# Mixture of experts after two attention layers: PSUM operands in the last merge of a sort, a later start of four products, three idle matrix products

**Profiler page.** One profiled execution on the slowest core, in us unless ns is written; L12 is line 12 of the kernel. 1 busy time (PEld: TensorE's weight loads), 2 busy tenths in 40 slices (PEclk: granted clock), 3 DMA queues, 4 the chain that ended last, 5 costly groups with the idle time before them and its releaser, 6 DMA issues. The chain is left out here.

```text
span 1245.4 us, 29480 instructions
## 1 busy us (share of the span) xinstructions
PE 1092.3 (88%) x11677; PEld 700.1 (56%) x11677; DVE 851.7 (68%) x1513; ACT 617.3 (50%) x1414; POOL 522.6 (42%) x453
## 2 busy tenths in 40 slices
PE   6799889899798879989787998976998989968898
PEld 4488644688534448744345854533665454444797
DVE  4788546788356877523896833588467589998555
ACT  2666445666334669633567923410564357844100
POOL 0676301667205985311796531023444037744100
PEclk9899999899999989999998999989899999988899
DMA  3200000200002210010220000000000011100001
GB/s 82 79 2 2 7 7 17 79 2 2 1 1 51 59 39 3 3 69 16 61 59 14 4 14 15 12 3 4 4 4 4 14 24 18 22 9 1 14 27 53
DMA packets 52791, 28.08 MB, mean 23 GB/s; under 512 B 35474, under 2 KB 46268, under 8 KB 52284
## 3 DMA queue, kind: packets, MB, share of 16 engines
q1 hardware_dynamic: 52668, 26.36, 8.6%
HBM read 17.17 MB, written 1.05 MB: 15 GB/s over the span
## 5 line engine op out<-in xcount | busy, mean ns | idle before, releaser
L359 POOL TENSOR_TENSOR A_pr<-A_pr,A_rs 128x1024 f32<-128x1024 f32 x64 | 121.2, 1895 | 56.7 <-DVE A_rs L426 56.6
L463 ACT ACTIVATE A_pr<-psb,A_nm 128x1024 f32<-128x1024 f32 x64 | 71.2, 1112 | 49.6 <-DVE A_nm L420 49.3
L416 DVE TENSOR_REDUCE A_mx<-psb 128x1 f32<-128x1024 f32 x64 | 78.1, 1220 | 8.7 <-PE psb L372 5.1
L1254 POOL TENSOR_TENSOR F_raw<-F_raw,F_rc 128x1024 f32<-128x1024 f32 x32 | 75.7, 2366 | 16.8 <-DVE F_raw L1324 16.3
L2068 PE MATMUL psb<-M_wd,M_gates 128*128 128x128 f32 x512 | 69.5, 279 | 0.0
L2004 PE MATMUL psb<-XL,M_wu 128*128 128x512 f32 x128 | 68.3, 616 | 1.2 <-ACT M_ST L2126 1.2
L2288 DVE TENSOR_TENSOR M_gates<-M_hall,psb 128x512 f32<-128x512 f32 x64 | 43.9, 688 | 36.0 <-PE psb L2063 35.9
L1107 POOL TENSOR_TENSOR A_KL<-A_kf,A_KH 128x512 fp32r<-128x512 f32 x16 | 22.0, 1377 | 109.1 <-ACT A_KH L1120 109.1
L1272 PE MATMUL psb<-F_wqkv,F_hst 128*128 128x512 f32 x128 | 62.3, 610 | 6.2 <-ACT F_hst L1335 4.5
L2007 PE MATMUL psb<-XL,M_wg 128*128 128x512 f32 x128 | 67.0, 605 | 0.0
L2068 PEld LDWEIGHTS psb<-M_wd,M_gates 128*128 128x128 f32 x512 | 64.0, 191 | 4.3 <-DVE M_gates L2288 2.5
(11 more groups left out here) (376 smaller groups left out, 2928.0 us busy)
## 6 DMA issues: line engine op xcount, KB each, us to landing
F_VS<-F_V SPq DMA_DIRECT2D x62, 128.0 KB, 2.3
F_raw<-in_c_xpos_dram SPq DMA_DIRECT2D x3, 1024.0 KB, 4.7
F_wqkv<-in_L_ffn_wqkv_dram SPq DMA_DIRECT2D x3, 768.0 KB, 7.0
A_w<-in_L_attn_w_dram SPq DMA_DIRECT2D x4, 256.0 KB, 3.5
M_wu<-in_L_ffn_Wup_dram SPq DMA_DIRECT2D x16, 64.0 KB, 2.1
M_wg<-in_L_ffn_Wgate_dram SPq DMA_DIRECT2D x16, 64.0 KB, 2.2
M_wd<-in_L_ffn_Wdown_dram SPq DMA_DIRECT2D x16, 64.0 KB, 1.8
M_sel<-in_c_select_dram SPq DMA_DIRECT2D x16, 64.0 KB, 1.9
```

Of the source, the lines that this page charges most:

```text
L359: pool.tensor_tensor(p, p, rs[:, u % 2:u % 2 + 1].broadcast_to([P, SEQ]), ALU.mult).then_inc(scaled, 1)
L416: dve.tensor_reduce(mx[:, u % 2:u % 2 + 1], sview(u), AX, ALU.max).then_inc(maxed, 1)
L463: act.activation(pr[:, u % NP, :], sview(u), ACT.Exp, bias=nm[:, u % 2:u % 2 + 1], scale=scale, accum_out=su[:, u % 2:u % 2 + 1]).then_inc ...
L1254: pool.tensor_tensor(rs[:, o, :], rs[:, o, :], rc[:, o, :], ALU.add).then_inc(unit, 1)
```

**Old kernel.**

| what | value |
|---|---|
| time, median of 3 (lowest to highest) | 1252.86 us (1250.28 to 1259.2) |
| the profiled execution: its time, its span | 1247.27 us, 1245.4 us |
| busy share of the span: PE, DVE, ACT, POOL | 88%, 68%, 50%, 42% |
| granted TensorE clock, 1080 to 1100 us, 1100 to 1120 us | 1.00, 0.79 |
| granted TensorE clock, 1120 to 1140 us, 1140 to 1160 us | 0.84, 0.76 |
| granted TensorE clock, 1160 to 1180 us, 1180 to 1220 us | 0.93, 1.00 |
| the last four products of GpSimd (L2169) | 8.67 us from 1146.77 us |

**Task.**

```python
def _grouped_routing_scores(router_scores):          # T = 2048 tokens, En = 64 experts
    order = jnp.argsort(-router_scores, axis=0)
    sorted_vals = jnp.take_along_axis(router_scores, order, axis=0)
    group_score = sorted_vals.reshape(Tq, G, En).sum(axis=1)      # G = 64, Tq = 32
    _, top_flat = jax.lax.top_k(group_score.reshape(-1), Tq * 16)
    ...
    fs = jnp.where(mask, router_scores, 0.0)
    return fs / (fs.sum(axis=-1, keepdims=True) + 1e-06)

fs = _grouped_routing_scores(softmax(xt @ Wr + br))
up = jnp.einsum('td,edh->teh', xt, Wup) + bup                     # H = 32 for each expert
gate = jnp.einsum('td,edh->teh', xt, Wgate) + bgate
h = jax.nn.silu(up) * gate * fs[:, :, None]
out = jnp.einsum('teh,ehd->td', h, Wdown) + fs @ bdown
```

**Change tried.** The merge of the sorted halves keeps one operand of each comparison in PSUM, in halves of 512, as the sort before it does. GpSimd waits for both parts of the choice before its last four products. VectorE runs two pairs of blocks, not one, before it waits for GpSimd's last product. TensorE runs three products, whose result nobody reads, behind the last units.

```diff
-            def step_views(i, low, high, next_low, next_high, c):
-                p, k = half_steps[i]
-                n = half_steps[i + 1][0] // 2 if k == 1 else k // 2
+            def next_bit(i):
+                p, k = half_steps[i]
+                return half_steps[i + 1][0] // 2 if k == 1 else k // 2
+
+            def step_views(k, n, mirror, low, high, next_low, next_high, c):
                 lo = low.rearrange("p (m c n) -> p m c n", c=2, n=n)[:, :, c, :]
                 hi = high.rearrange("p (m c n) -> p m c n", c=2, n=n)
-                hi = hi[:, :, 1 - c, ::-1] if k == p and k > 2 else hi[:, :, 1 - c, :] if k == p and k > 1 else hi[:, :, c, :]
+                hi = hi[:, :, c, :] if not mirror else hi[:, :, 1 - c, ::-1] if n > 1 else hi[:, :, 1 - c, :]
...
                     for u in range(NU - AFTER + 1, NU):
                         unit(u)
+                    for _ in range(3):
+                        pe.matmul(bank[3], fold[:], XL[:, 0:CH], start=True, stop=True)
                     pe.wait_ge(copied, NU)
...
                     for u in range(NU):
                         pool.wait_ge(copied, u + 1)
+                        if u == NU - AFTER:
+                            pool.wait_ge(chosen, 2)
                         pool.tensor_tensor(hall_of(u), hall_of(u), gate_of(u), ALU.mult).then_inc(joined, 1)
...
-                    step(dve.tensor_scalar(FAB[0:E, 0, :], runs[E:P, :], -1.0, None, ALU.mult))
-                    dve.tensor_tensor(FAB[0:E, 1, :], runs[0:E, :], FAB[0:E, 0, :], ALU.max)
-                    step(dve.tensor_tensor(FAB[E:P, 1, :], runs[0:E, :], FAB[0:E, 0, :], ALU.min))
-                    for i, k in enumerate(full_steps):
-                        lo, hi = views(FAB[:, 1 - i % 2, :], k)
-                        dlo, dhi = views(FAB[:, i % 2, :], k)
-                        dve.tensor_tensor(dlo, lo, hi, ALU.max)
-                        step(dve.tensor_tensor(dhi, lo, hi, ALU.min))
-                    ranked = FAB[:, 1 - len(full_steps) % 2, :].rearrange("p (q n) -> p q n", n=GROUP)
+                    step(dve.tensor_scalar(psb[0:E, 0:2, :].rearrange("p a n -> p (a n)"), runs[E:P, :], -1.0, None, ALU.mult))
+                    merged = [FAB[:, 0, 0:CH], FAB[:, 0, CH:SEQ]]
+                    for h, to in enumerate((merged[0], highs[0])):
+                        dve.tensor_tensor(to[0:E, :], runs[0:E, cs(h)], psb[0:E, h, :], ALU.max)
+                        step(dve.tensor_tensor(to[E:P, :], runs[0:E, cs(h)], psb[0:E, h, :], ALU.min))
+                    for i, k in enumerate(full_steps[:-1]):
+                        for c in range(2):
+                            lo, hi, dlo, dhi = step_views(k, k // 2, False, merged[i % 2], highs[i % 2], merged[1 - i % 2], highs[1 - i % 2], c)
+                            dve.tensor_tensor(dlo, lo, hi, ALU.max)
+                            last = dve.tensor_tensor(dhi, lo, hi, ALU.min)
+                        step(last)
+                    i = len(full_steps) - 1
+                    k = full_steps[-1]
+                    whole = FAB[:, 1, :].rearrange("p (m o k) -> p m o k", o=2, k=k)
+                    lo, hi = (v.rearrange("p (m k) -> p m k", k=k) for v in (merged[i % 2], highs[i % 2]))
+                    dve.tensor_tensor(whole[:, :, 0, :], lo, hi, ALU.max)
+                    step(dve.tensor_tensor(whole[:, :, 1, :], lo, hi, ALU.min))
+                    ranked = FAB[:, 1, :].rearrange("p (q n) -> p q n", n=GROUP)
...
-                    dve.wait_ge(joined, NU - SLOTS + 2)
+                    dve.wait_ge(joined, NU - AFTER)
                     pair(0, True)
+                    pair(1, False)
                     dve.wait_ge(joined, NU)
-                    with dve.Fori(1, PAIRS) as i:
+                    with dve.Fori(2, PAIRS) as i:
                         pair(i, False)
```

More of the change, by code:

```diff
@@ L2203, in _ @@
                             dve.wait_ge(compared, 4 * i + 1)
+                        p, k = half_steps[i]
                         for c in range(2):
-                            lo, hi, dlo, dhi = step_views(i, lows[i % 2], highs[i % 2], lows[1 - i % 2], highs[1 - i % 2], c)
+                            lo, hi, dlo, dhi = step_views(k, next_bit(i), k == p and k > 1, lows[i % 2], highs[i % 2], lows[1 - i % 2], highs[1 - i % 2], c)
                             dve.tensor_tensor(dlo, lo, hi, ALU.max).then_inc(compared, 1)
```

**After the run.** The kernel now needs 0.67% less time.

The kernel with the change took 1242.92 us (median of 7, 1240.21 to 1247.11), the kernel before 1251.76 us (median of 7, 1249.12 to 1259.2). The medians lie 8.8 us apart. The recorded ratio is 0.9933, with a 95% interval of 0.9904 to 0.9962: 8.4 us less, between 4.8 and 12.0.

What follows compares the result with a forecast made beforehand. The prediction took a serial VectorE chain of sorting, ranking and selecting as the bound, with TensorE mostly waiting. 6 + 1 + 3.5 - 0.7 + 1 = 10.8 us off 1252.86 gave 1242 or less, taken as 1241 us, range 1234 to 1249.

Steps and rivals of the forecast that it cites:

- The merge: From the negation to the group sums: VectorE's merge of the sorted halves takes 10.2 us, saving 6 us.
- the clock behind the merge: TensorE around the group sums: its shorter idle time may keep its clock up, saving 1 us more.
- The choice: VectorE's selection of scores: four 1024-wide operations run without GpSimd beside them, saving about 3.5 us.
- What is given back behind the choice: Subtractions after the scores are chosen: GpSimd's products slow them, giving back 0.7 us.
- The clock kept behind the choice: 32 base passes, 5.76 us before: idle products let them lose 1.5 us, less half a microsecond of waiting.
- The feared slower course: Downward loop: TensorE starts at lower clock, some 20 us nearly double, kernel about 1260 us; chance of over 1% slower 0.04.

**Why the prediction was right, and where its sum was off.**

**The main cause.** The time fell because the merge of the two sorted halves no longer has VectorE operations with both operands in SBUF, which took turns with GpSimd's products. The merge took 9.9 us in place of 16.2: 9.9 in each of the five traces with the new merge, 16.2 in both with the old one beside a working GpSimd. With the new merge alone the kernel took 0.9953 of the time before (0.9928 to 0.9977), about 5.9 us less (2.9 to 9.0), where the whole change took 8.4 less (4.8 to 12.0). That it is the meeting and not the form was shown by the old merge with GpSimd held idle: the same instructions took 9.2 us.

**The merge: right.** The prediction estimated 10.2 us from a 0.69 us comparison without GpSimd and a 0.42 us one with an operand in PSUM, and a gain of 6 us; it was 6.3. The Trainium skill (SBUF — State Buffer, section "Who interferes with whom") says that a VectorE instruction with two SBUF inputs contends with a GpSimd instruction that reads SBUF, and that one with at most one SBUF input does not, outside modes that use two ports, which copies can enter. The runs agree: 1.63 against 0.69 us for a 512-wide comparison, and copies of 64 x 8, which have one input in SBUF, waited too (1.2 us for one in place of 0.17).

**One microsecond for the clock behind the merge: half of it came, and not for certain.** The prediction took 1 us from TensorE's shorter idle time ahead of the transposes of the group sums. TensorE idled 2.24 us in place of 7.49, its transposes took 1.93 us in place of 3.65, and from their start to the end of the counting behind them it took 27.4 us in place of 29.0: 1.5 us won (27.4 to 29.1 us over the five traces with the new merge). Ahead of it 1.0 us was lost that the prediction had not seen: now that the merge ends early, GpSimd is still at work, and the four copies of 8 columns behind the sums took 1.72 us in place of 0.70. The net is 0.5 us. With the new merge alone the transposes took 2.73 us, with the same idle time of 2.24 us, the clock fell to 0.50 within them, and nothing was won to set against the lost 1.0. What decided between the two was not tested.

**The choice: right.** This is the stretch in which VectorE works out which scores are kept, and for which GpSimd's last four products now wait. Predicted 3.5 us, measured 3.4 from the scan to the first subtraction; the 1024-wide addition took 1.22 us (predicted 1.3).

**What is given back behind the choice: the step that was too small.** The prediction put it at 0.7 us. Since GpSimd is released by the choice, its four products start with the four subtractions, which have two operands in SBUF as well, and these took 5.72 us in place of 2.49. With GpSimd held until the subtractions were over, TensorE's first downward product came 6.95 us behind the first subtraction in place of 8.5: 1.5 us were given back on the path. In the traced execution of the change VectorE started first, by 0.01 us. In two other traces with GpSimd waiting for the choice, both without the idle products, GpSimd started first, by 0.21 and 0.19 us, and the stretch took 10.3 us, more than the 9.2 before; so the change's own trace may show its better case. With the wait for the choice alone the kernel's time was 0.9987 of before (0.9964 to 1.0011), no clear gain, although the choice itself was 3.2 us shorter there.

**The clock kept behind the choice: more than predicted, and not shown to be the idle products' doing.** The prediction took 1 us for it, from base passes of 5.76 us at a partly lowered clock. They took 4.0 us. With the change less the idle products the clock fell to 0.5 at the base passes, which took 4.84 us; but there GpSimd also held up the first subtraction, which made TensorE's idle time longer. With the subtractions free of GpSimd it was 6.95 us to the first downward product both with and without the products, 2.3 us less than the 9.2 before, and the clock stayed at 1.00 without them too. So, as far as these runs show, the products repair only a loss that the held subtractions make; what they bring in the change itself was not measured with all else equal.

**The sum.** Predicted 10.8 us, measured 10.4 between the first sorted copy and the end, and 8.4 (4.8 to 12.0) in whole times. Term by term it was 6.3 us for the merge (6 predicted), 0.5 for the clock behind it (1), 3.4 for the choice (3.5), 0.8 for the stretch behind the choice (0.3, as 1 less 0.7), and 0.6 lost in the downward loop (none foreseen). The large terms were right; that the small ones nearly cancelled is luck. The executions differ by several microseconds ahead of the block, so that whole times can't separate 8.4 from 10.8. The feared slower course, a downward loop begun at the lower clock, did not come: the clock was 1.00 from 1156 us, and the loop took 80.2 us (79.7 before; 79.4 to 80.2 over all eight traces).

**What to carry to other kernels.**

Where GpSimd works beside VectorE, look for VectorE operations with two operands in SBUF that take about twice what the same form takes elsewhere in the trace; put one operand in PSUM, or move GpSimd's work to where VectorE reads PSUM anyway. When a wait moves the meeting, look at which operation it meets next, down to tiny copies, and release GpSimd behind the last of them. Products made only to hold the clock are worth testing against a shorter wait, which may make them needless: here the stretch took 6.95 us with and without them once nothing held the subtractions.

**What the hardware showed that was not expected.**

A copy of 64 x 8 elements, 0.17 us by itself, waits out a whole product of GpSimd: three of four waited out one each, and the four took 3.84 us beside three products of together 3.70 us. Who starts first matters: with GpSimd's product 0.01 us behind the first subtraction, TensorE's first selection began 0.83 us after that subtraction's start; with it 0.19 us ahead, 1.77 us after. GpSimd pays too: its last four products took 8.67 us beside the choice, 6.85 beside the subtractions, and 4.95 behind them, where VectorE's products had one operand in PSUM or it stood still.
